# Moving a layer norm's GpSimd work, the turning of its rows and three small products inside a four-layer recurrent tower

## The chip, the cores and the metric

One core of a Trainium2 chip runs the whole kernel in one launch. The metric is device microseconds; lower is better. The kernel before took 751.99 us in the median of three runs (748.63 to 754.51).

## The reference, cut to what matters

A small language model: 8 sequences of 256 tokens, width 192. Embedded tokens pass a tower of four recurrent layers, then one linear-attention block, then a mixture of experts, each added to its input. The change lies in the tower alone. One layer is

```
h = layernorm(x) * g + b
u, v = split(h @ Win.T + b_in)
uc = causal depthwise convolution of u, 4 taps
delta, Bm, Cm = softplus(uc @ wd.T + bd), uc @ wB.T + bB, uc @ wC.T + bC
h_t = exp(-delta_t) * h_(t-1) + uc_t * Bm_t        # scan over the tokens
y_t = sum(h_t * C_t)                                # one number a token
x = x + (y * sigmoid(v)) @ wo.T + bo
```

All products are to be as exact as float32. The kernel splits each operand into a high part that TensorE takes in one pass and a low part (what the high part leaves), and adds products of the parts: five matmuls for each 128 output columns.

## The kernel before, in words

The 2048 tokens are cut into four chunks of 512, and the tower is a loop over 16 steps: step i handles layer l = i // 4 and chunk c = i % 4. The work of one chunk is spread over several steps, so that in step i the engines work on different chunks at once. Every engine has an instruction stream of its own, written out by hand, and runs it strictly in order; semaphores tie the streams together.

TensorE (line 906 on), in step i: the u products for chunk i (three groups of five matmuls, UA, UV and VA, into three PSUM tiles); the turning (transposing) of the next normalized rows, `pe_tr(i + 1)` at line 888, eight transposes into the PSUM tiles TP; row sums for chunk i-2; the output products of chunk i-2 (`op`, twenty matmuls); the other row sums, which end y; and the z products for chunk i-1 (BZ, ZA, BA, CA, CB, five groups of five), which give decay, input and read-out of the scan. In the third step of a layer (c = 2), if another layer follows, `pe_beta` (line 901) multiplies that layer's weights by the norm's shift: twelve matmuls with one output column, between the output products and the second sums.

ScalarE in step i: u and the convolution's first tap (lines 524 and 528), two sigmoids, the high part of the turned rows (409), the gate's high part (543), y (552), the convolution's high part (557), the decays (567), in some steps the high parts of the next layer's weights, and last the normalized rows of chunk i+2 (`act_ln`, line 393), which need rs and nb from GpSimd.

VectorE in step i: the other three taps (797, six instructions), the turned rows' low halves (602), x += output * y for chunk i-2 (821), the statistics of chunk i+2's rows (590, 595, tile mv), the scan's input (834), the scan (843), the read-out hc (850); then, by the step, one low part of the next layer's weights (227 and 231): u in c = 2, z in c = 3, o in c = 0. The sum with the beta products (`add_beta`, line 217) stands ahead of the x update in c = 2.

GpSimd in step i: the gate's two low halves (`low_gate`, lines 306 and 308), the convolution's two low halves (`low_conv`, 317 and 319: the first writes uclo, the second the lower rows of uchi), `pool_rs(i + 2)` (four instructions on tiles of 128 x 4: ve, nm, rs by a power, nb; lines 263 to 268), and x + bout (334).

So rows normalized at the end of step i are turned in step i+1 and enter the u products of step i+2.

Of the kernel before, what the change touches and what calls it, by code (L numbers as in the profile page):

```python
# [7 lines left out]
ALU = mybir.AluOpType  # L8
# [4 lines left out]
B, S, D, LAYERS, KC, V = 8, 256, 192, 4, 4, 8000  # L13
T = B * S
NT = T // P
H2 = 2
DH = D // H2
DB = D - P
PH = (P, DB)
# [19 lines left out]
STEPS = LAYERS * NC  # L39
# [4 lines left out]
G_, B_, BU, W0, CVB, BV, BD, W1, W2, W3, BBM, BCM, UB = range(13)  # L44
# [3 lines left out]
def blocks(nc, A, out, keep):  # L48

    with ExitStack() as ctx:  # L50
# [44 lines left out]
        pc = sb("pc", [P, LAYERS + 1, H2, NPC])  # L95
        bout = sb("bout", [P, D])
        widths = (("u", 2 * D), ("z", 3 * D), ("o", D))
        wst = {k: sb("wst_" + k, [P, H2, n]) for k, n in widths}
# [60 lines left out]
        s = {}  # L159
# [57 lines left out]
        def add_beta(dv, l):  # L217

            ub = pc[:, l, 0, UB:UB + 3]
            return dv.tensor_tensor(ub, MM[3][:, 8:11], ub, ALU.add)  # L220

        def low_w(dv, k, l):

# [12 lines left out]
        def _(pl):  # L236
# [74 lines left out]
            def low_conv(i):  # L311
                p = i % 2
                pl.wait_ge(s["ac_uchi"], i + 1)
                if i >= 2:
                    pl.wait_ge(s["pe_c"], 2 * (i - 1))
                hi, lo = uchi[:, p], uclo[:, p]
                pl.tensor_tensor(lo, uc[:, p, 0, :], hi[:, 0, :].bitcast(F32), ALU.subtract).then_inc(s["dv_uclo"], 1)
                pl.wait_ge(s["dv_uclo"], 2 * i + 1)
                pl.tensor_tensor(hi[DB:P, 1, :], uc[0:DB, p, 1, :], hi[0:DB, 1, :].bitcast(F32), ALU.subtract).then_inc(s["dv_uclo"], 1)
                pl.wait_ge(s["dv_uclo"], 2 * i + 2)  # L320

            for i in range(STEPS):
                c, l, p = i % NC, i // NC, i % 2
                if i:
                    low_gate(i)
                    low_conv(i)
                    pool_rs(i + 2)
                else:
                    low_conv(i)
                    low_gate(i)  # L330
                pl.wait_ge(s["ac_xn"], TPC * (i + 1))
                pl.wait_ge(s["dw_b"], 16 * (i // NC + 1))
                xx = X[:, TPC * c:TPC * (c + 1), :]
                pl.tensor_tensor(xx, xx, bout[:].unsqueeze(1).broadcast_to([P, TPC, D]), ALU.add).then_inc(s["bou"], 1)
# [400 lines left out]
        def _(dv):  # L735
# [50 lines left out]
            for i in range(STEPS + 2):  # L786
# [24 lines left out]
                if 2 <= i:  # L811
                    k = i - 2
                    kc = k % NC
                    dv.wait_ge(s["ac_y"], k + 1)
                    if c == 2 and l + 1 < LAYERS:
                        add_beta(dv, l + 1).then_inc(s["dv_phi"], 1)
                    dv.wait_ge(s["bou"], k + 1)
                    for t in range(TPC):
                        dv.wait_ge(s["pe_o"], 2 * k + t // 2 + 1)
                        xx = X[:, TPC * kc + t, :]  # L820
                        dv.scalar_tensor_tensor(out=xx, in0=OP[t // 2][:, (t % 2) * D:(t % 2 + 1) * D], scalar=y[:, t:t + 1],
                                                in1=xx, op0=ALU.mult, op1=ALU.add).then_inc(s["dv_x"], 1)
                if i:
                    dve_ln(dv, i + 2)
                if 1 <= i <= STEPS:
# [21 lines left out]
                    for h in range(H2):  # L847
# [4 lines left out]
                                                scalar=pc[r, k // NC, h, BCM:BCM + 1], in1=hs[r, h, :, 1:],  # L852
                                                op0=ALU.add, op1=ALU.mult).then_inc(s["dv_hc"], 1)
                if c == 2 and l + 1 < LAYERS:
                    low_w(dv, "u", l + 1)
                if c == 3 and l + 1 < LAYERS:
                    low_w(dv, "z", l + 1)
# [36 lines left out]
                    r = pe.transpose(TP[h][0:PH[h], t * P:(t + 1) * P], xn[:, j % 2, t, h * P:h * P + PH[h]], ident[:])  # L894
                r.then_inc(s["pe_t"], 1)

        def pe_beta(pe, l):
            pe.wait_ge(s["dw_u"], 16 * (l + 1))
            for n, c in enumerate((UA, UV, VA)):
                for h in range(H2):  # L900
                    r = pe.matmul(MM[3][:, 8 + n:9 + n], wst["u"][0:PH[h], h, c], pc[0:PH[h], l, h, B_:B_ + 1],
                                  start=(h == 0), stop=(h == 1))
            return r

        @block.tensor
        def _(pe):
            pe.wait_ge(s["ld_c"], 16)
            pe_beta(pe, 0).then_inc(s["pe_ph"], 1)
            pe.wait_ge(s["ident_ok"], 2)
            pe.wait_ge(s["pads"], 3)  # L910
            pe_tr(pe, 0)
            for i in range(STEPS + 2):
                l, c, p = i // NC, i % NC, i % 2
                if i < STEPS:
                    pe.wait_ge(s["dv_hlo"], 2 * (i + 1))
                    pe.wait_ge(s["lo_wu"], l + 1)
                    x = (hhi[:, p], hlo[:, p], ALL)
                    wu = whi["u"][l % 2], wlo["u"][l % 2]
                    if i >= 2:
                        pe.wait_ge(s["ac_dec"], 2 * (i - 1))  # L920
                        pe.wait_ge(s["dv_inp"], 2 * (i - 1))
                    five(pe, MM[0][:], *wu, UA, *x).then_inc(s["pe_u"], 1)
                    five(pe, MM[1][:], *wu, UV, *x).then_inc(s["pe_u"], 1)
                    if i >= 2:
                        pe.wait_ge(s["dv_hc"], 2 * (i - 2) + 1)
                    five(pe, MM[2][:], *wu, VA, *x).then_inc(s["pe_v"], 1)
                if i <= STEPS:
                    pe_tr(pe, i + 1)
                if i == 0:
                    pe.wait_ge(s["dv_phi"], 2)  # L930
                    for h in range(H2):
                        r = pe.transpose(MM[3][:, h * NS:(h + 1) * NS], slots1[:, h * P:(h + 1) * P], ident[:])
                    r.then_inc(s["pe_ph"], 1)
                if i == STEPS + 1:
                    pe_keys(pe, 0)
                    pe_tr(pe, STEPS + 2)
                if 2 <= i:
                    k = i - 2
                    def sums(tiles):
                        for t in tiles:  # L940
                            for h in range(H2):
                                r = pe.matmul(MM[3][:, t:t + 1], hc[0:PH[h], k % 2, h, t * P:(t + 1) * P], ones[0:PH[h], 0:1],  # L942
                                              start=(h == 0), stop=(h == 1))
                        return r

                    pe.wait_ge(s["dv_hc"], 2 * (k + 1))
                    sums((0, 1))
                    pe.wait_ge(s["dv_sglo"], 2 * (k + 1))
                    pe.wait_ge(s["lo_wo"], k // NC + 1)
                    for t in range(TPC):  # L950
                        if k >= 1 and t % 2 == 0:
                            pe.wait_ge(s["dv_x"], TPC * (k - 1) + t + 2)
                        r = five(pe, OP[t // 2][:, (t % 2) * D:(t % 2 + 1) * D], whi["o"][k // NC % 2], wlo["o"][k // NC % 2], slice(0, D),
                                 sghi[:, k % 3], sglo[:, k % 3], slice(t * P, (t + 1) * P), rows=True)
                        if t % 2:
                            r.then_inc(s["pe_o"], 1)
                    if c == 2 and l + 1 < LAYERS:
                        pe_beta(pe, l + 1)
                    sums((2, 3)).then_inc(s["pe_y"], 1)
                if i == STEPS + 1:  # L960
                    pe_keys(pe, 1)
                if 1 <= i <= STEPS:
                    k = i - 1
                    pe.wait_ge(s["dv_uclo"], 2 * (k + 1))
                    pe.wait_ge(s["lo_wz"], k // NC + 1)
                    x = (uchi[:, k % 2], uclo[:, k % 2], ALL)
                    z = whi["z"][k // NC % 2], wlo["z"][k // NC % 2]
                    if i == 1:
                        pe.wait_ge(s["dv_phi"], 4)
                    if i < STEPS:  # L970
                        pe.wait_ge(s["ac_u"], 2 * i + 1)
                    five(pe, MM[0][:], *z, BZ, *x).then_inc(s["pe_bz"], 1)
                    if k >= 1:
                        pe.wait_ge(s["ac_y"], k)
                    if c == 2 and l + 1 < LAYERS:
                        pe.wait_ge(s["dv_phi"], 5 + l)
                    five(pe, MM[3][:], *z, ZA, *x).then_inc(s["pe_z"], 1)
                    if i < STEPS:
                        pe.wait_ge(s["ac_sig"], 2 * i + 1)
                    five(pe, MM[1][:], *z, BA, *x).then_inc(s["pe_b"], 1)  # L980
                    if i < STEPS:
                        pe.wait_ge(s["ac_sig"], 2 * i + 2)
                    five(pe, MM[2][:], *z, CA, *x).then_inc(s["pe_c"], 1)
                    pe.wait_ge(s["ac_dec"], 2 * k + 2)
                    five(pe, MM[3][0:DB, :], *z, CB, *x).then_inc(s["pe_c"], 1)
# [881 lines left out]
```

## Time and profile before

| | us |
|---|---|
| median of three runs | 751.99 |
| the profiled execution's own time | 749.91 |
| its span, first to last instruction | 748.2 |
| TensorE busy | 641.3 (86%) |
| VectorE busy | 451.8 (60%) |
| ScalarE busy | 373.3 (50%) |
| GpSimd busy | 278.0 (37%) |

The tower fills the span from about 25 us to 333 us; attention and mixture follow. Busy time of TensorE counts matmuls at whichever of its two clocks was granted, 2.4 or 1.2 GHz: a stretch can be fully busy and still half as fast as it could be. The mean granted clock of the whole span is 0.916 of the full one. The profiled execution is 2.1 us below the median.

### The profile page before, as it was taken

Reading aid. Unit: us, or ns where it says so; the run is one execution under the profiler, and the core shown is the slowest. Engines: PE = TensorE matmul, PEld = TensorE weight load, DVE = VectorE, ACT = ScalarE, POOL = GpSimd, SP = SyncE. Lnnn points to the kernel's source line nnn. Section 1 sums busy time; section 2 is a strip of 40 time slices with the busy share of each in tenths; the row PEclk is TensorE's granted clock in tenths of the full one; section 3 lists DMA queues with packets and bytes.
Section 4 is the critical chain, followed back from the end, with each engine's and each line's share of the span. In section 5 each row is a group of like instructions: output and inputs, shape, how many; then the busy total and the mean of one; then the engine's idle time right before and its main releaser. Section 6 shows DMA issues by size and latency. Waiting matters only on the chain.

```text
span 748.2 us, 11308 instructions
## 1 busy us (share of the span) xinstructions
PE 641.3 (86%) x3966; PEld 550.2 (74%) x3966; DVE 451.8 (60%) x1067; ACT 373.3 (50%) x944; POOL 278.0 (37%) x286
## 2 busy tenths in 40 slices
PE   1469989999999899698776788787999799999996
PEld 1358878877788787587765777554777599999995
DVE  6697868799669597745775565344566233333333
ACT  1765755665655555635565778444556222222220
POOL 6886455646545556625574321122000011111110
PEclk9977969999789699979998899999899799999999
DMA  6600010001000000000000200042400179999972
GB/s 120 164 0 1 1 59 11 1 2 59 11 1 2 5 1 1 0 1 1 1 0 1 64 0 1 7 133 91 193 1 2 55 246 310 323 302 326 324 241 101
DMA packets 24064, 59.19 MB, mean 79 GB/s; under 512 B 5496, under 2 KB 13040, under 8 KB 24008
## 3 DMA queue, kind: packets, MB, share of 16 engines
q1 hardware_dynamic: 19616, 53.70, 22.3%
q0 software_dynamic: 4128, 4.57, 3.0%
q8 instruction: 32, 0.52, 0.3%
q10 hardware_dynamic: 264, 0.20, 0.1%
q14 instruction: 24, 0.20, 0.1%
HBM read 53.70 MB, written 1.57 MB: 74 GB/s over the span
## 4 chain that ended last, share of the span: by engine, by line
PE 58%; DVE 13%; POOL 11%; ACT 9%; issue 7%; DMA 2%; SPq 0%; POOLq 0%; DVEq 0%; ACTq 0%
PE mm L184 13%; PE mm L1752 8%; PE op L1770 6%; PE op L184 5%; PE mm L1758 5%; PE mm L942 4%; DVE uc L797 2%; PE op L1738 2%; ACT xn L393 2%; PE op L1740 2%; PE tp L894 2%; DVE sl2T L1587 1%; POOL nb L268 1%; POOL rs L266 1%; PE mm L1720 1%
## 5 line engine op out<-in xcount | busy, mean ns | idle before, releaser
L1608 DVE SCALAR_TENSOR_TENSOR ac<-mm,b1b,gl 128x128 f32<-128x128 f32 x128 | 36.0, 344 | 92.3 <-ACT gl L1475 92.3
L797 DVE SCALAR_TENSOR_TENSOR uc<-u,pc,uc 128x512 f32<-128x512 f32 (+1 forms) x96 | 75.5, 800 | 26.5 <-ACT uc L528 24.1
L1378 POOL DMA_DIRECT2D oall<-osb x30 | 20.8, 693 | 187.4 <-DVE osb L1600 187.4
L1475 ACT ACTIVATE gl<-mm,b1b 128x128 f32<-128x128 f32 x128 | 36.5, 368 | 97.7 <-PE mm L1758 97.7
L184 PE MATMUL mm<-uchi,whi_z 128*128 128x512 f32 (+1 forms) x160 | 72.4, 452 | 3.1 <-ACT dec L567 3.1
L393 ACT ACTIVATE xn<-X,nb,rs 128x192 f32<-128x192 f32 x80 | 37.3, 538 | 69.8 <-POOL nb L268 69.8
L184 PE MATMUL mm<-uchi,wlo_z 128*128 128x512 f32 (+1 forms) x160 | 69.5, 435 | 0.0
L1752 PE MATMUL mm<-sl2T,w1b 128*128 128x128 f32 x512 | 63.9, 279 | 1.5 <-DVE sl2T L1587 1.5
L1752 PEld LDWEIGHTS mm<-sl2T,w1b 128*128 128x128 f32 x512 | 62.6, 195 | 2.0 <-DVE sl2T L1587 1.9
L306 POOL TENSOR_TENSOR sglo<-sig,sghi 128x512 fp32r<-128x512 f32 x16 | 22.3, 1394 | 102.6 <-ACT sghi L543 102.6
L1770 PE MATMUL op<-w2b,ac 128*128 128x192 f32 x256 | 50.2, 339 | 0.2 <-DVE ac L1608 0.2
L894 PE MATMUL tp<-ident,xn 128*128 128x128 f32 (+1 forms) x160 | 23.4, 294 | 26.5 <-ACT xn L393 26.5
L184 PE MATMUL mm<-hhi,whi_u 128*128 128x512 f32 x96 | 41.4, 431 | 4.7 <-DVE hc L850 2.4
L942 PEld LDWEIGHTS mm<-ones,hc 128*128 128x128 f32 (+1 forms) x256 | 43.6, 213 | 1.6
L942 PE MATMUL mm<-ones,hc 128*128 128x1 f32 (+1 forms) x256 | 44.4, 268 | 0.0
L1770 PEld LDWEIGHTS op<-w2b,ac 128*128 128x128 f32 x256 | 40.7, 189 | 4.3 <-DVE ac L1608 0.7
L894 PEld LDWEIGHTS tp<-ident,xn 128*128 128x128 f32 (+1 forms) x160 | 18.4, 133 | 32.0 <-ACT xn L393 18.4
L184 PEld LDWEIGHTS mm<-uchi,whi_z 128*128 128x128 f32 (+1 forms) x160 | 32.6, 203 | 12.5 <-ACT dec L567 3.5
L843 DVE TENSOR_TENSOR_SCAN hs<-dec,inp 128x1028 f32<-128x1028 f32 x16 | 40.9, 2554 | 0.6
L184 PEld LDWEIGHTS mm<-uchi,wlo_z 128*128 128x128 f32 (+1 forms) x160 | 32.7, 204 | 10.5 <-issue 0.2
L184 PE MATMUL mm<-hhi,wlo_u 128*128 128x512 f32 x96 | 40.0, 416 | 0.0
L184 PE MATMUL op<-whi_o,sghi 128*128 128x192 f32 x128 | 38.8, 318 | 0.0
(277 smaller groups left out, 1705.9 us busy)
## 6 DMA issues: line engine op xcount, KB each, us to landing
w1b<-w SPq DMA_DIRECT2D x32, 768.0 KB, 8.6
w2b<-w SPq DMA_DIRECT2D x32, 384.0 KB, 4.7
wsl<-wsl SPq DMA_DIRECT2D x8, 576.0 KB
b2b<-b SPq DMA_DIRECT2D x32, 96.0 KB, 7.0
oall<-osb POOLq DMA_DIRECT2D x30, 96.0 KB, 7.2
wst_z<-wz SPq DMA_DIRECT2D x4, 576.0 KB, 5.6
wst_u<-wu SPq DMA_DIRECT2D x4, 384.0 KB, 3.5
out<-X SPq DMA_DIRECT2D x8, 192.0 KB, 1.9
```

Source lines behind the costliest of these rows:

```text
L184: r = pe.matmul(dst, x if rows else w, w if rows else x, start=(n == 0), stop=(n == 4))
L306: pl.tensor_tensor(lo, sig[:, 0, :], hi[:, 0, :].bitcast(F32), ALU.subtract).then_inc(s["dv_sglo"], 1)
L393: ac.activation(xn[:, j % 2, t, :], X[:, TPC * c + t, :], ACT.Identity, bias=nb[:, j % 2, t:t + 1], scale=rs[:, j % 2, t:t + 1]).then_inc( ...
L797: dv.scalar_tensor_tensor(out=o, in0=u[r, p, h, :, k:k + S], scalar=pc[r, l, h, W1 + k - 1:W1 + k], in1=o, op0=ALU.mult, op1=ALU.add).then ...
L843: dv.tensor_tensor_scan(flat(hs), flat(dec), flat(inp), 0.0, ALU.mult, ALU.add).then_inc(s["dv_scan"], 1)
L894: r = pe.transpose(TP[h][0:PH[h], t * P:(t + 1) * P], xn[:, j % 2, t, h * P:h * P + PH[h]], ident[:])
L942: r = pe.matmul(MM[3][:, t:t + 1], hc[0:PH[h], k % 2, h, t * P:(t + 1) * P], ones[0:PH[h], 0:1], start=(h == 0), stop=(h == 1))
L1475: ac.activation(gl[:, n % 2, c, :], MM[2 * (n % 2) + 1][:, c * P:(c + 1) * P], ACT.Gelu_apprx_tanh, bias=b1b[:, k, HID // P + c:HID // P + ...
L1608: dv.scalar_tensor_tensor(out=ac2[:, n % 2, c, :], in0=MM[2 * (n % 2)][:, c * P:(c + 1) * P], scalar=b1b[:, k, c:c + 1], in1=gl[:, n % 2, ...
L1752: pe.matmul(MM[2 * (n % 2) + half][:, cs], w1b[n][:, half * HID + c * P:half * HID + (c + 1) * P], x[:, 0], start=(c == 0), stop=False)
L1758: r = pe.matmul(MM[2 * (n % 2) + half][:, cs], w1b[n][rows, 2 * HID + c * P:2 * HID + (c + 1) * P], x[rows, 1], start=False, stop=(c == HI ...
L1770: r = pe.matmul(OP[n % 2][:, 0:D], ac2[:, n % 2, c, :], w2b[n][:, c, :], start=(c == 0), stop=(c == 3))
```

## The change

`pool_rs(i + 2)` moves, in all steps but the first, from behind `low_conv` to between its two instructions, with a wait for its own nb before the second. `pe_tr(i + 1)` moves from behind VA to between UV and VA. `pe_beta` is split into three parts of four matmuls, writes to TP[0] instead of MM[3], and moves behind BZ, ZA and BA of the same step's z products; `add_beta` reads it there, at the end of VectorE's step in c = 2 instead of ahead of the x update. New waits keep TP[0] in order: the beta products wait for the turned rows' low halves, and the turn in c = 3 waits for `add_beta`. No instruction is added or removed, and no DMA is moved.

```diff
             def low_conv(i):
 ...
                 pl.tensor_tensor(lo, uc[:, p, 0, :], hi[:, 0, :].bitcast(F32), ALU.subtract).then_inc(s["dv_uclo"], 1)
+                if i:
+                    pool_rs(i + 2)
+                    pl.wait_ge(s["pl_nb"], i + 3)
                 pl.wait_ge(s["dv_uclo"], 2 * i + 1)
 ...
                     low_gate(i)
                     low_conv(i)
-                    pool_rs(i + 2)
 ... VectorE
                     dv.wait_ge(s["ac_y"], k + 1)
-                    if c == 2 and l + 1 < LAYERS:
-                        add_beta(dv, l + 1).then_inc(s["dv_phi"], 1)
 ...
                 if c == 2 and l + 1 < LAYERS:
+                    dv.wait_ge(s["pe_ph"], 3 + l)
+                    add_beta(dv, l + 1).then_inc(s["dv_phi"], 1)
                     low_w(dv, "u", l + 1)
 ... TensorE
                     five(pe, MM[1][:], *wu, UV, *x).then_inc(s["pe_u"], 1)
+                if c == 3 and l + 1 < LAYERS:
+                    pe.wait_ge(s["dv_phi"], 5 + l)
+                if i <= STEPS:
+                    pe_tr(pe, i + 1)
+                if i < STEPS:
                     if i >= 2:
                         pe.wait_ge(s["dv_hc"], 2 * (i - 2) + 1)
                     five(pe, MM[2][:], *wu, VA, *x).then_inc(s["pe_v"], 1)
-                if i <= STEPS:
-                    pe_tr(pe, i + 1)
 ...
-                    if c == 2 and l + 1 < LAYERS:
-                        pe_beta(pe, l + 1)
                     sums((2, 3)).then_inc(s["pe_y"], 1)
 ...
-                    if c == 2 and l + 1 < LAYERS:
-                        pe.wait_ge(s["dv_phi"], 5 + l)
+                    beta = c == 2 and l + 1 < LAYERS
+                    if beta:
+                        pe.wait_ge(s["dw_u"], 16 * (l + 2))
+                        pe.wait_ge(s["dv_hlo"], 2 * (i + 2))
+                        pe_beta(pe, l + 1, 0)
                     five(pe, MM[3][:], *z, ZA, *x).then_inc(s["pe_z"], 1)
+                    if beta:
+                        pe_beta(pe, l + 1, 1)
 ...
                     five(pe, MM[1][:], *z, BA, *x).then_inc(s["pe_b"], 1)
+                    if beta:
+                        pe_beta(pe, l + 1, 2).then_inc(s["pe_ph"], 1)
```

The first layer's beta products, at the kernel's start, also write TP[0], and the first turn waits until they are read (`lo_wu`).

## Rows read from the trace of the kernel before

**Rows 1.** The page: granted TensorE clock in 40 equal slices of the span.

```profile
PEclk9977969999789699979998899999899799999999
```

**Rows 2.** Windows, turn to turn: span, busy (instructions) by engine, clock, DMA share, GB/s.

```profile
62.50:82.40 19.90, 19.87 (x96) 16.82 (x97) 14.66 (x28) 14.33 (x23) 8.54 (x9) 0.83 0.00 0
82.40:99.50 17.10, 15.09 (x85) 12.54 (x84) 14.74 (x27) 8.96 (x17) 12.11 (x9) 1.00 0.01 1
99.50:120.70 21.20, 21.20 (x84) 18.12 (x85) 14.74 (x27) 12.48 (x21) 8.54 (x9) 0.68 0.15 52
120.70:136.20 15.50, 15.14 (x86) 12.56 (x84) 13.21 (x25) 8.44 (x15) 10.65 (x9) 1.00 0.05 14
136.20:283.00 146.80, 140.40 (x696) 117.15 (x696) 118.34 (x210) 88.27 (x145) 78.32 (x72) 0.88 0.03 10
300.30:317.60 17.30, 11.64 (x69) 9.78 (x69) 13.50 (x25) 10.28 (x17) 10.44 (x9) 0.93 0.00 0
```

**Rows 3.** Waits of TensorE and ScalarE, 40 to 345 us: total, times, longest (us).

```profile
PE tp L894 <- ACT xn L393: 14.5, 9, 5.7
ACT xn L393 <- POOL nb L268: 56.4, 13, 6.8
```

**Rows 4.** Chain that ended last, steps 14 and 15: start, us, what.

```profile
281.56 1.41 ACT xn L393 x3
...
293.32 1.30 POOL uchi L319
294.71 2.11 POOL ve L263
...
298.88 1.41 ACT xn L393 x3
```

**Rows 5.** Timeline, step 7, VectorE and GpSimd: start, us, engine, line, operation, tiles.

```profile
166.07 0.36 DVE L595 BATCH_NORM_AGGREGATE mv<-st 128x2 f32<-128x6 f32 x4
166.58 0.23 POOL L263 TENSOR_SCALAR ve<-mv 128x4 f32<-128x4 f32 x1 [0.34 <-DVE mv L595]
167.09 1.03 POOL L266 TENSOR_TENSOR rs<-ve,mhalf 128x4 f32<-128x4 f32 x1
167.76 2.30 DVE L843 TENSOR_TENSOR_SCAN hs<-dec,inp 128x1028 f32<-128x1028 f32 x1
168.20 1.85 POOL L268 TENSOR_TENSOR nb<-nm,rs 128x4 f32<-128x4 f32 x1
171.42 1.63 DVE L227 TENSOR_TENSOR wlo_z<-wst_z,whi_z 128x1152 fp32r<-128x1152 f32 x1
```

**Rows 6.** Timeline of ScalarE from step 7 into step 8.

```profile
170.09 1.86 ACT L393 ACTIVATE xn<-X,nb,rs 128x192 f32<-128x192 f32 x4 [4.81 <-POOL nb L268]
172.56 0.82 ACT L528 ACTIVATE uc<-u,pc 128x512 f32<-128x512 f32 x1
177.06 1.05 ACT L543 CAST sghi<-sig 128x1024 fp32r<-128x1024 f32 x1
```

**Rows 7.** Timeline, step 6: nb, x + bout and the scan.

```profile
149.41 0.20 POOL L268 TENSOR_TENSOR nb<-nm,rs 128x4 f32<-128x4 f32 x1
149.57 1.85 POOL L334 TENSOR_TENSOR X<-X,bout 128x768 f32<-128x768 f32 x1
149.72 3.85 DVE L843 TENSOR_TENSOR_SCAN hs<-dec,inp 128x1028 f32<-128x1028 f32 x1
```

**Rows 8.** Timeline, step 7: the convolution's taps and the gate's low halves.

```profile
155.99 6.37 DVE L797 SCALAR_TENSOR_TENSOR uc<-u,pc,uc 128x512 f32<-128x512 f32 x6
158.87 1.28 POOL L306 TENSOR_TENSOR sglo<-sig,sghi 128x512 fp32r<-128x512 f32 x1 [7.45 <-ACT sghi L543]
160.22 1.60 POOL L308 TENSOR_TENSOR sghi<-sig,sghi 64x512 fp32r<-64x512 f32 x1
```

**Rows 9.** Costliest groups of VectorE, 120.7 to 136.2 us (step 5): busy us, mean ns.

```profile
L797 DVE SCALAR_TENSOR_TENSOR uc<-u,pc,uc 128x512 f32<-128x512 f32 (+1 forms) x6 | 4.4, 744 | 0.1
```

**Rows 10.** Windows: beta with sums; z after it; z without; a stall; another.

```profile
140.57:143.59 3.02, 3.02 (x22) 2.87 (x20) 2.77 (x4) 1.72 (x3) 1.23 (x1) 1.00 0.00 0
143.59:151.06 7.47, 7.47 (x26) 5.68 (x26) 5.51 (x16) 5.45 (x10) 6.99 (x9) 0.77 0.00 0
87.90:93.83 5.93, 5.93 (x27) 4.54 (x27) 5.79 (x16) 2.89 (x5) 5.53 (x6) 1.00 0.00 0
97.49:100.28 2.79, 0.78 (x7) 0.78 (x8) 0.00 (x1) 2.66 (x6) 1.82 (x2) 1.00 0.00 0
299.06:300.34 1.28, 0.00 (x0) 0.00 (x1) 0.00 (x0) 1.28 (x4) 1.10 (x1) 1.00 0.00 0
```

More of the change, by code:

```diff
@@ L219, in add_beta @@
             ub = pc[:, l, 0, UB:UB + 3]
-            return dv.tensor_tensor(ub, MM[3][:, 8:11], ub, ALU.add)
+            return dv.tensor_tensor(ub, TP[0][:, 0:3], ub, ALU.add)
         def low_w(dv, k, l):
@@ L895, in pe_tr, with pe_beta @@
                 r.then_inc(s["pe_t"], 1)
[L897 to L902, printed above, removed]
+        def pe_beta(pe, l, n):
+            for h in range(H2):
+                r = pe.matmul(TP[0][:, n:n + 1], wst["u"][0:PH[h], h, (UA, UV, VA)[n]], pc[0:PH[h], l, h, B_:B_ + 1],
+                              start=(h == 0), stop=(h == 1))
             return r
@@ L907, in _ @@
             pe.wait_ge(s["ld_c"], 16)
-            pe_beta(pe, 0).then_inc(s["pe_ph"], 1)
+            pe.wait_ge(s["dw_u"], 16)
+            for n in range(3):
+                r = pe_beta(pe, 0, n)
+            r.then_inc(s["pe_ph"], 1)
             pe.wait_ge(s["ident_ok"], 2)
             pe.wait_ge(s["pads"], 3)
+            pe.wait_ge(s["lo_wu"], 1)
             pe_tr(pe, 0)
```

## The prediction

> **What bounds the kernel now.** The page's clock line is read first [rows 1]: the clock is granted in full for most of the span, but in the tower, its first 333 us, it dips again and again. The windows then cut the tower from one turn of the rows to the next [rows 2]. A step of the same work takes 15.5 us in one place and 21.2 in another. At the full clock it holds 15.1 us of TensorE work; the 17.1 us step holds as much and 2.0 us of idling. The 21.2 us step has no idle time: its clock is 0.68, so 6.1 us of it are matmuls at 1.2 GHz. The waits say what TensorE idles for [rows 3]: the turn waits for xn of ScalarE (14.5 us in nine times), and xn waits for nb of GpSimd (56.4 us in thirteen). The chain shows the loop behind it [rows 4]: xn, u, sigmoids, gate, GpSimd's four low halves, then ve, held for 2.1 us where it takes 0.23 elsewhere, then nm, rs, nb and the next xn, 17.3 us after the last one. So TensorE's 15.1 us is not the only limit: this loop takes 17.3, and where it makes the turn late, the clock falls.
>
> What held ve was the scan. In step 7 nb, 0.20 us when alone [rows 7], took 1.85 and ended with the scan [rows 5]; in step 6 the scan, 2.3 us, took 3.85 since x + bout had begun first [rows 7]. GpSimd's instructions and VectorE's that read two tiles of SBUF wait for each other here.
>
> The clock is lost in two ways. A turn that came 2.0 us late was followed at once by half clock [rows 2, 10]; one that came 1.28 us late was not. And the twelve beta products with eight sums, 3.0 us of one-column matmuls, were followed by z products in 7.5 us instead of 5.9 [rows 10]; the first layer's lost 2.8 us in the same place (19.9 us for a step of 15.1 and 1.8 for beta) [rows 2].
>
> **The change, part by part.** *Pool's rs.* Between mv's end and the scan's start lie 1.33 us; ve starts 0.15 us after mv, and nb 1.62 us after ve [rows 5]. So with GpSimd free for it at mv, nb is ready 0.45 us after the scan has begun and is held until the scan ends, as in step 7. Only where the scan's input waits that long for BA does nb slip through. What the move saves is thus not the whole of 3 us but what now follows the scan: nm, rs, and nb with their gaps, 1.6 us. In numbers: xn's end to the scan's end is 282.97 to 296.82, 13.85 us [rows 4]; nb comes with the scan's end, xn takes 1.9 [rows 6]; the loop becomes **15.75 us**, 0.6 above TensorE's own.
>
> uchi and x + bout are queued behind pool_rs and go behind the scan (1.3 and 1.85 us [rows 4, 7]); the first is wanted by z only in the next step, so nobody waits for it. But they take the port until 3.25 us after the scan, gaps included, and the next convolution, which needs it, may start 1.9 + 1.43 (xn's end to the first tap's) = 3.33 us after the scan [rows 6]. This fits by 0.1. A weight's low part put between them does not: that of z takes 1.3 us (1.63 with a wait [rows 5]), so the convolution after c = 3 starts some 1.1 late; that of o, a third as wide, costs 0.4. A late convolution can also meet the gate's low halves: six taps take 4.4 us alone [rows 9] and took 6.37 with two of them [rows 8], 1.0 us each.
>
> Where nb does slip through, uchi starts just ahead of the scan and holds it by up to 1.3 us; that occurs in c = 2, where TensorE has the last word.
>
> By the trace, rs itself does not hold the scan: it ran 0.36 us into a scan that took its usual 2.30 [rows 5]. The Trainium skill, page "SBUF — State Buffer", section "SBUF: two separate sides", has it that whichever of the two starts first keeps the pair for its whole instruction; by that each scan would start 0.36 us later, some 5 us over thirteen steps. The sum goes by the row.
>
> *The turn ahead of VA.* It asks for xn five matmuls, 1.2 us (5.93 for 25 [rows 10]), earlier, and VA now stands behind it. TensorE's work is the same; what changes is that VA no longer covers 1.2 us of xn's lateness, but covers hc's. y comes 1.2 us later after the turn, which hides behind taps and low halves (7.3 us). I cost it at nothing; without that cover it is 1.2 us a step, the price in a rival below.
>
> *Beta.* Twelve products at 3.02/20 = 0.15 us are 1.8 us [rows 10], no longer in one stretch with the sums, so I take the half-clock stretch behind them as gone. y comes 1.8 us sooner in c = 2; BA's end comes 1.2 later, and the scan with it. add_beta now stands behind the scan and hc, with the low part of u and the next taps behind it, and the turn in c = 3 waits for it: an estimate of 0.4 us. Ends for beta: nothing gained (the clock falls all the same, 19.9) to 2.8 gained.
>
> *The rest.* The new waits on landed weights and on the first layer's sums fall where TensorE idles for the first rows anyway; no DMA and no queue position of one changes, so SyncE's queue is as before.
>
> **The sum**, by step, at full clock. c = 2: 15.1 + 1.8 + 0.4 = 17.3. c = 3: 15.75 + 1.0 (the sigmoids run early there and one low half meets the taps) = 16.7. c = 0: 15.75 + 1.1, and from nothing to 1.2 more if the taps meet a low half: 17.4. c = 1: 15.75 + 0.4 = 16.1. Together 67.5, against 73.7 in the first layer (19.9, 17.1, 21.2 and 15.5 [rows 2]). The rest to the fifteenth step repeats it: two more layers took 146.8. So 220.5 - 3 x 67.5 = 18.0 us saved. The two steps ahead of the last, without weights, go from 17.3 to 15.75: 3.1. Step 1 has the first gain alone: 1.6. The last turn now waits 5.7 us (17.3 less 11.6 busy [rows 2]) and is followed by half clock; it will wait less: from 0 to 4, I take 1. That makes 23.7.
>
> Against it stands the clock. The turn that ends c = 0 will be late by 17.4 - 15.1 = 2.3 us (1.7 to 2.9), between the 1.28 that did no harm and beyond the 2.0 that did. A fall there makes the c = 1 step 21.2 long instead of 16.1: 5.1. I take it in one or two of the three layers, 7.6. Saved: 16.1 us of the profiled 749.9; the median lies 2.1 above, so 752.0 - 16 = **736 us**. With no fall it is 728.
>
> The Trainium skill, page "TensorE: Matmul & The Clock Gate", section "HAM oscillation — how this bites in real kernels", warns only of idle gaps longer than any here but the tower's last; by that no turn would cost the clock and the time is 728. The trace disagrees: half clock followed 2.0 us of idling at once, with low activity behind it.
>
> **Rivals.** *The clock holds at every late turn*: 728. For it speaks the harmless 1.28 us, against it the 2.0. *TensorE alone bounds it*: nb slips ahead of the scan everywhere, nothing collides. Then 17.3 + 3 x 15.1 = 62.6 a layer, 32.7 saved, 1.6 in step 1, 4.4 in the two steps, 4 at the end: 709. Against it stands the 0.45 us.
> *The clock falls in every layer*: 3 x 5.1 of the 23.7 go: 744. The 21.2 us step of now, slow after 2.0 us, speaks for it.
> *Nothing changes*: the change does not free xn. Step 7 speaks for it: GpSimd stood idle for mv there [rows 5], so an earlier place in its queue gives nothing, and the turn's move leaves VA's 1.2 us uncovered in 15 steps, 18 us. 746 to 752.
> *Slower*: the taps meet the gate's low halves in every step, not in two of four. A loop of 15.75 + 2.0 makes each turn 2.6 us late, past the 2.0, so the clock falls in every second step (after a slow one the loop has caught up): 21.2 and 16.7 in turn, 18.95 against 18.2 over 15 steps: 11 us slower, 763. It decides from 2.0 us of lateness in more than one step a layer; for it speaks that the fit is 0.1 us.
>
> **Chances.** Forecast (one or two falls, 733 to 739) 0.35; the clock holds 0.15; every layer falls 0.18; TensorE alone 0.10; nothing 0.12; slower 0.10. The range of 719 to 750 leaves out the last, TensorE alone's own figure and the edge of "nothing". What a measurement can tell from no change is about 1%, 7.5 us: faster, below 744.5, are the forecast, the clock that holds, TensorE alone and two thirds of the falls in every layer, 0.72; same 0.19; slower 0.09.
>
> **What would show it.** Right: nb ends with the scan, xn follows within 0.1 us; GpSimd's uchi stands behind the scan; z in c = 2 without half clock; steps of 16 to 17 us; half clock left mostly behind late turns of c = 0. Wrong: steps of 15.1 (the loop is not the limit), nb held by another instruction, or half clock in two steps of a layer.

## The result, and the profile after

The changed kernel takes **717.08 us**, the median of four runs (714.68 to 722.91), against 750.96 (748.63 to 754.51) for the kernel before on the same chip: a ratio of 0.9556, with an interval of 0.9481 to 0.9631. That is 4.4% faster, 19 us below the forecast of 736, and just below the stated range of 719 to 750. Here and below, ratios are taken from runs in the chip's faster state alone, so a ratio can differ a little from that of the two medians. The profiled execution took 714.68 us, with a span of 713.0 where before it was 748.2, so the two spans differ by 35.2 us.

First the page of the changed kernel, the granted TensorE clock in 40 equal slices of the span, against [rows 1]:

```profile
PEclk9988999999999999999989999995999799999999
```

From slice 5 on the dips inside the tower, which now ends at 303 us (slice 17), are gone. The windows, turn to turn, show the same. The columns are those of [rows 2]: span, busy time (instructions) of PE, PEld, DVE, ACT and POOL, the clock, the DMA share, GB/s. Here they are for c = 2, 3, 0 and 1 of the first layer, then for two layers in one row, then for the last two tower steps:

```profile
61.70:78.90 17.20, 17.01 (x98) 14.38 (x97) 14.39 (x27) 13.51 (x22) 11.79 (x10) 1.00 0.00 0
78.90:94.40 15.50, 15.13 (x84) 12.58 (x84) 14.89 (x28) 9.73 (x18) 9.51 (x10) 1.00 0.01 2
94.40:110.90 16.50, 15.16 (x85) 12.62 (x85) 15.50 (x27) 10.48 (x18) 12.04 (x10) 1.00 0.20 67
110.90:126.50 15.60, 15.11 (x85) 12.58 (x85) 13.44 (x25) 10.38 (x18) 10.51 (x10) 1.00 0.04 13
126.50:256.00 129.50, 124.76 (x696) 104.30 (x696) 116.36 (x210) 88.10 (x145) 87.54 (x73) 1.00 0.04 12
...
271.60:287.20 15.60, 12.82 (x75) 10.75 (x75) 13.39 (x25) 10.34 (x17) 10.17 (x10) 1.00 0.00 0
287.20:303.20 16.00, 15.55 (x80) 13.27 (x80) 9.17 (x19) 4.53 (x10) 4.86 (x5) 0.89 0.00 1
```

A layer is 64.8 us (17.2, 15.5, 16.5, 15.6) where it was 73.7, and the two layers behind it take 129.5 where they took 146.8. The clock is full in all of them. TensorE's busy time in a step without beta is 15.1 us as before; what shrank is its idling and the time that its matmuls spent at 1.2 GHz.

The waits from 40 to 312 us, against [rows 3] (engine, what waits, for what: us in total, times, longest):

```profile
ACT xn L395 <- POOL nb L268: 48.7, 13, 4.5
PE tp L896 <- ACT xn L395: 10.3, 12, 2.8
```

xn still waits for nb thirteen times, and the turn for xn twelve times, but for 10.3 us in all where it was 14.5. What changed is where GpSimd makes nb. The timeline of step 5 after (start, duration, engine, line, operation, tiles) answers to [rows 5]:

```profile
120.56 0.37 DVE L597 BATCH_NORM_AGGREGATE mv<-st 128x2 f32<-128x6 f32 x4
121.17 0.23 POOL L263 TENSOR_SCALAR ve<-mv 128x4 f32<-128x4 f32 x1
...
121.68 1.03 POOL L266 TENSOR_TENSOR rs<-ve,mhalf 128x4 f32<-128x4 f32 x1
122.25 2.30 DVE L843 TENSOR_TENSOR_SCAN hs<-dec,inp 128x1028 f32<-128x1028 f32 x1
122.79 1.75 POOL L268 TENSOR_TENSOR nb<-nm,rs 128x4 f32<-128x4 f32 x1
124.58 1.86 ACT L395 ACTIVATE xn<-X,nb,rs 128x192 f32<-128x192 f32 x4 [3.67 <-POOL nb L268]
124.62 1.30 POOL L322 TENSOR_TENSOR uchi<-uc,uchi 64x512 fp32r<-64x512 f32 x1
125.99 1.82 POOL L336 TENSOR_TENSOR X<-X,bout 128x768 f32<-128x768 f32 x1
```

ve, nm and rs are done when the scan has run 0.46 us; nb, the last of the four, is held for 1.75 us and ends with the scan (124.54 and 124.55). xn follows within 0.1 us. uchi and x + bout stand behind the scan.

In c = 2 it is the other way about, as the prediction said. There the scan's input waits for BA, nb comes first, and uchi, begun just ahead of the scan, makes it last 3.08 us for 2.30:

```profile
73.61 0.20 POOL L268 TENSOR_TENSOR nb<-nm,rs 128x4 f32<-128x4 f32 x1
73.89 1.29 POOL L322 TENSOR_TENSOR uchi<-uc,uchi 64x512 fp32r<-64x512 f32 x1
74.25 3.08 DVE L843 TENSOR_TENSOR_SCAN hs<-dec,inp 128x1028 f32<-128x1028 f32 x1
```

The chain that ended last in the changed kernel, steps 14 and 15 (start, us, what), against [rows 4]:

```profile
254.55 1.42 ACT xn L395 x3
...
270.13 1.42 ACT xn L395 x3
...
283.51 1.72 POOL nb L268
...
285.71 1.42 ACT xn L395 x3
```

From xn to xn it is 15.58 us, where it was 17.32. The loop through GpSimd still sets these steps, and it is now 0.5 us longer than TensorE's own work.

### The profile page after: what moved, and what is told of

Same layout as the page of the kernel before. It is cut to its first block, busy times and chain, and to the rows that moved or that the text cites. A ratio compares the mean times of both kernels' runs of the same rounds, so it can differ in the third digit from the quotient of the medians.

```text
span 713.0 us, 11309 instructions
## 1 busy us (share of the span) xinstructions
PE 613.1 (86%) x3966; PEld 525.7 (74%) x3966; DVE 450.8 (63%) x1067; ACT 372.6 (52%) x944; POOL 290.6 (41%) x286
## 4 chain that ended last, share of the span: by engine, by line
PE 58%; DVE 19%; ACT 8%; POOL 7%; issue 6%; DMA 2%; SPq 0%; DVEq 0%; ACTq 0%; POOLq 0%
PE mm L184 13%; PE mm L1764 8%; PE op L1782 7%; PE op L184 5%; PE mm L1770 5%; DVE uc L799 4%; PE mm L949 4%; ACT xn L395 2%; PE op L1750 2%; PE tp L896 2%; PE op L1752 2%; DVE sl2T L1599 2%; POOL nb L268 1%; PE mm L1732 1%; DVE hs L843 1%
## 5 line engine op out<-in xcount | busy, mean ns | idle before, releaser
L799 DVE SCALAR_TENSOR_TENSOR uc<-u,pc,uc 128x512 f32<-128x512 f32 (+1 forms) x96 | 77.9, 825 | 18.1 <-ACT uc L530 15.9
L184 PE MATMUL mm<-uchi,whi_z 128*128 128x512 f32 (+1 forms) x160 | 66.2, 413 | 5.2 <-ACT dec L569 5.2
L184 PE MATMUL mm<-uchi,wlo_z 128*128 128x512 f32 (+1 forms) x160 | 63.7, 398 | 0.0
L306 POOL TENSOR_TENSOR sglo<-sig,sghi 128x512 fp32r<-128x512 f32 x16 | 23.6, 1476 | 65.5 <-ACT sghi L545 65.4
L949 PEld LDWEIGHTS mm<-ones,hc 128*128 128x128 f32 (+1 forms) x256 | 39.1, 187 | 2.7
L896 PEld LDWEIGHTS tp<-ident,xn 128*128 128x128 f32 (+1 forms) x160 | 17.8, 133 | 30.4 <-ACT xn L395 16.5
L336 POOL TENSOR_TENSOR X<-X,bout 128x768 f32<-128x768 f32 x16 | 39.7, 2479 | 1.3
L843 DVE TENSOR_TENSOR_SCAN hs<-dec,inp 128x1028 f32<-128x1028 f32 x16 | 39.1, 2444 | 0.6
L949 PE MATMUL mm<-ones,hc 128*128 128x1 f32 (+1 forms) x256 | 39.0, 247 | 0.0
L184 PEld LDWEIGHTS mm<-uchi,whi_z 128*128 128x128 f32 (+1 forms) x160 | 28.4, 178 | 13.0 <-ACT dec L569 5.6
L1770 PE MATMUL mm<-sl2T,w1b 64*128 64x128 f32 x512 | 37.7, 287 | 0.0
```

The source lines that it names most:

```text
L184: r = pe.matmul(dst, x if rows else w, w if rows else x, start=(n == 0), stop=(n == 4))
L799: dv.scalar_tensor_tensor(out=o, in0=u[r, p, h, :, k:k + S], scalar=pc[r, l, h, W1 + k - 1:W1 + k], in1=o, op0=ALU.mult, op1=ALU.add).then ...
L843: dv.tensor_tensor_scan(flat(hs), flat(dec), flat(inp), 0.0, ALU.mult, ALU.add).then_inc(s["dv_scan"], 1)
L1770: r = pe.matmul(MM[2 * (n % 2) + half][:, cs], w1b[n][rows, 2 * HID + c * P:2 * HID + (c + 1) * P], x[rows, 1], start=False, stop=(c == HI ...
```

## The experiments

Theory A, the prediction's, has it that GpSimd's move shortens the loop, and that part of it is given back by collisions at the SBUF port (one of the two engines waiting for the other, as in [rows 5, 7]) and by the clock falling after late turns. Its rivals for the surprise were that the turn or beta's split gains by itself, since both touch TensorE's clock (B), and that nb ahead of the scan, at 0.20 us, would have been better still (C). Each ratio is to runs of the kernel before on the same chip; their medians are 753.50, 751.40 and 752.29 us for the three groups of experiments.

**One part alone.** Three kernels make one of the three edits in the kernel before.

`e_pool`, GpSimd's rs only:

```
 pl.tensor_tensor(lo, uc[:, p, 0, :], ...)
+if i:
+    pool_rs(i + 2)
+    pl.wait_ge(s["pl_nb"], i + 3)
...
 low_conv(i)
-pool_rs(i + 2)
```

> The kernel before with the GpSimd move alone. Theory: the loop of xn, gate, low halves, rs and back is the limit, and it is shortened from 17.3 to 15.7 us by this part alone; the half-clock stretches behind late turns go, those behind the twelve beta products stay (about 7 us in three layers). 724 us, between 718 and 731. Rival, the parts work only together: over 738, with half clock still behind late turns.

Measured: 721.77 us (719.01 to 722.73), ratio 0.9566 (0.9522 to 0.9609). That is the ratio of the whole change, within the intervals, and inside the theory's range. Its windows, for the same steps as above:

```profile
61.70:80.00 18.30, 18.30 (x98) 15.56 (x96) 14.66 (x28) 13.76 (x22) 11.26 (x10) 0.91 0.00 1
80.00:94.90 14.90, 14.90 (x85) 12.67 (x84) 14.62 (x27) 9.50 (x18) 9.83 (x9) 1.00 0.00 1
94.90:110.90 16.00, 15.44 (x86) 12.52 (x85) 14.85 (x27) 10.14 (x17) 11.51 (x10) 1.00 0.21 69
110.90:126.50 15.60, 15.17 (x85) 12.55 (x84) 13.42 (x25) 10.29 (x18) 10.48 (x10) 1.00 0.05 14
...
287.20:307.00 19.80, 19.80 (x79) 17.19 (x80) 9.10 (x19) 5.23 (x11) 2.97 (x6) 0.66 0.00 1
```

The half clock behind beta is still there (c = 2: 18.3 us, clock 0.91), yet the layer is 64.8 us as with the whole change: what c = 2 loses, c = 3 and c = 0 give back, since there the loop and not TensorE had the last word. Only the last step keeps a loss (19.8 against 16.0), where the wait for the last turn is 3.8 us instead of 2.8 and the half clock after it lasts longer (a clock of 0.66 for the step, and of 0.89 in the changed kernel).

`e_turn`, the transposes ahead of VA only:

```
+if i <= STEPS:
+    pe_tr(pe, i + 1)
 five(pe, MM[2][:], *wu, VA, *x).then_inc(s["pe_v"], 1)
-if i <= STEPS:
-    pe_tr(pe, i + 1)
```

> The kernel before with the turn ahead of the last u products alone. Theory: xn comes as late as before and the turn asks for it 1.2 us sooner, so the waits grow and the clock falls as before: 751 us, 746 to 757. Rival, five 512-column matmuls behind the turn keep the clock up: 735 us or less, with full clock after waits of 2 us and more.

Measured: 753.03 us (747.48 to 754.96), ratio 0.9988 (0.996 to 1.0015): nothing, as its theory had it. The rival had part of the clock right. Its windows, c = 3, 0 and 1 of the first layer and the two layers behind it:

```profile
81.80:100.30 18.50, 15.13 (x84) 12.59 (x84) 15.53 (x27) 10.84 (x19) 11.94 (x10) 1.00 0.00 1
100.30:118.80 18.50, 16.75 (x85) 13.84 (x85) 15.33 (x26) 10.43 (x18) 10.84 (x9) 0.91 0.18 59
118.80:136.10 17.30, 15.12 (x85) 12.60 (x85) 13.70 (x26) 10.40 (x18) 10.43 (x9) 1.00 0.04 11
136.10:280.00 143.90, 128.26 (x697) 106.53 (x697) 120.65 (x210) 88.36 (x145) 80.63 (x72) 0.98 0.03 11
```

The clock is far better than in [rows 2] (0.91 and not 0.68 in c = 0), and these steps are no shorter in sum: 18.5, 18.5 and 17.3 against 17.1, 21.2 and 15.5, so 54.3 against 53.8. What the clock gives back, TensorE idles away: over the two layers it is busy 128.3 us where it was 140.4, and the stretch is only 2.9 us shorter (143.9 against 146.8), in the shortest of the ten runs.

`e_beta`, beta's products between the z products only:

```
-if c == 2 and l + 1 < LAYERS:
-    pe_beta(pe, l + 1)
...
+    pe_beta(pe, l + 1, 0)
 five(pe, MM[3][:], *z, ZA, *x).then_inc(s["pe_z"], 1)
+    pe_beta(pe, l + 1, 1)
```

> The kernel before with the beta products alone moved between the z products. Theory: the half-clock stretches in the third step of three layers go (2.8, 1.5 and 2.8 us), the late turns and what follows them stay: 744 us, 740 to 748. Rival, the loop gives the time back one step later: 749 to 753.

Measured: 752.39 us (746.12 to 758.57), ratio 0.9973 (0.994 to 1.0007): nothing. The theory of 744 missed, and the rival, 749 to 753, came true. The kept trace is of the longest of the ten runs (758.57 us) and is not read here. So B falls for each of the two alone.

**Two of the three.** `e_turn_beta` is the change without GpSimd's move, `e_pool_turn` without beta's, `e_pool_beta` without the turn's; each diff is two of the three above.

> The changed kernel without the GpSimd move (turn and beta products moved). Theory: as beta alone, 744 us, 739 to 749, since rs is still behind both low halves and the turns are late. Rival, turn and beta carry the gain: below 730.

> The changed kernel without the move of the beta products. Theory: half clock behind the beta products comes back in three layers: 724 us, 720 to 729. Rival, beta had no part in it: 717.

> The changed kernel without the move of the turn. Theory: the turn's place is worth nothing, as the loop sets the steps: 717 us, 714 to 721. Rival, with the sums right behind the turn instead of VA the clock falls after the 1.3 us wait in each layer: 727 or more.

Measured: without GpSimd's move 749.16 us (744.26 to 758.34), 0.9936 (0.9905 to 0.9968). Without beta's 728.44 (719.19 to 728.71), 0.9683 (0.965 to 0.9715). Without the turn's 724.33 (723.99 to 726.83), 0.9638 (0.9601 to 0.9675). The first, just above its theory's range, says that the two TensorE edits together are worth about 0.6% by themselves (0.3 to 1.0). The second lies in its theory's range (720 to 729), and the third between its theory (714 to 721) and its rival (727). Both came out a little slower than GpSimd's move alone, which no theory here foretold. Their profiled executions have, like `e_pool`, a last step of 19.9 us at half clock, and layers a little longer: from xn to xn 65.5 us without the turn's and 65.7 and 65.9 without beta's, where `e_pool` and the change have 64.8. That is 1.3 and 1.9 us in two layers, a part of the difference in the ratios. The profiled execution of `e_pool_turn` (719.19 us) is 9 us below the other four of its runs, so it can't show what those lost.

So the whole change and GpSimd's move were run again side by side, as `t_after` and `t_pool`, unedited.

> The changed kernel as it is, beside the GpSimd move alone on the same chip. Theory now: the loop sets every step of a layer, so turn and beta products add nothing there; what they add is a shorter wait and less half clock at the tower's last turn: 0 to 8 us ahead of the GpSimd move alone. Rival: no difference at all beyond 2 us, or behind it.

> The GpSimd move alone, beside the changed kernel: 0.951 to 0.961 of the kernel before by the theory that the loop is all, 4 us or more behind the changed kernel only if the clock of single stretches counts.

Measured: 720.79 us (713.75 to 726.69), 0.9572 (0.9528 to 0.9615), against 722.71 (716.73 to 724.29), 0.9605 (0.957 to 0.9641). The intervals overlap, so theory and rival are not told apart: what turn and beta add to GpSimd's move is some tenths of a per cent or nothing.

**nb ahead of the scan.** `n_nb_first` lets nb through: the scan waits for it, and GpSimd's work behind nb waits for the scan.

```
 VectorE, ahead of the scan:
+if k and i < STEPS:
+    dv.wait_ge(s["pl_nb"], i + 3)
 GpSimd, behind pool_rs:
 pl.wait_ge(s["pl_nb"], i + 3)
+pl.wait_ge(s["dv_scan"], i)
```

> The changed kernel in which the scan waits for nb, and the second low half for the scan. Theory: nb is held by the scan in all steps but c = 2; ahead of it the scan comes 0.6 us later and nb 1.7 to 1.9 us sooner, the loop falls below TensorE's 15.1 us, and steps of 15.5, 16.4 and 15.6 us become 15.1 to 15.4: 710 us, 706 to 713. Rival, VectorE is the limit and the later scan costs 0.6 us a step: 720 to 726.

Measured: 747.81 us (744.28 to 754.61), 0.9955 (0.9922 to 0.9988). Nearly all of the gain is lost, though nb takes 0.20 us; neither the theory (706 to 713) nor the rival (720 to 726) foresaw that. Its timeline, where c = 3 goes over into c = 0, nb first and the rest in order of time:

```profile
167.32 0.20 POOL L268 TENSOR_TENSOR nb<-nm,rs 128x4 f32<-128x4 f32 x1
...
167.65 2.30 DVE L846 TENSOR_TENSOR_SCAN hs<-dec,inp 128x1028 f32<-128x1028 f32 x1 [0.51 <-POOL nb L268]
...
171.45 2.87 POOL L337 TENSOR_TENSOR X<-X,bout 128x768 f32<-128x768 f32 x1
...
172.58 8.02 DVE L800 SCALAR_TENSOR_TENSOR uc<-u,pc,uc 128x512 f32<-128x512 f32 x6
...
176.31 1.26 POOL L306 TENSOR_TENSOR sglo<-sig,sghi 128x512 fp32r<-128x512 f32 x1 [1.98 <-ACT sghi L546]
177.65 1.62 POOL L308 TENSOR_TENSOR sghi<-sig,sghi 64x512 fp32r<-64x512 f32 x1
```

nb at 167.32 lets xn go 2.4 us earlier than the scan's end (169.95) would, and u and the taps with it. They arrive while x + bout runs and still run when the gate's low halves come: six taps last 8.02 us, where they take 4.4 alone [rows 9]. The costliest groups from 60 to 288 us name it too (busy us, mean ns | idle before). The taps of `n_nb_first`:

```profile
L800 DVE SCALAR_TENSOR_TENSOR uc<-u,pc,uc 128x512 f32<-128x512 f32 (+1 forms) x76 | 86.6, 1154 | 6.0 <-ACT uc L531 4.1
```

and of the changed kernel:

```profile
L799 DVE SCALAR_TENSOR_TENSOR uc<-u,pc,uc 128x512 f32<-128x512 f32 (+1 forms) x84 | 64.2, 779 | 17.8 <-ACT uc L530 15.9
```

In the changed kernel the taps wait 17.8 us for ScalarE and then run nearly clear, 779 ns each; here they wait 6.0 and run into GpSimd, 1154 ns. C falls in the form tried here, with GpSimd's work behind nb waiting for the scan: the scan that holds nb also holds xn, and so keeps most of the taps behind GpSimd's x + bout.

`n_nb_gate` adds a wait that keeps the gate's low halves off the taps; `n_gate` puts that wait alone into the changed kernel.

```
 low_gate: pl.wait_ge(s["ac_sghi"], i + 1)
+pl.wait_ge(s["dv_conv"], 6 * (i + 1))
```

> The scan waits for nb (as in the earlier run), and the gate's low halves wait for the convolution's taps. Theory: that run lost 31 us because taps, x + bout and the gate's low halves met (taps of 7.9 us in place of 4.5); without the low halves among them taps take at most 6.4 and steps 15 to 16.8: 716 to 726. Rival, the scan's later start is the loss: 740 or more as before.

> The changed kernel with the gate's low halves waiting for the taps. Theory: in the changed kernel they hardly meet (taps of 4.5 to 4.6 us in all but one step of a layer), so nothing changes: 714 to 721. Rival, the predicted meeting of 1.0 us a step is there unseen and its removal gains: 710 or less.

Measured: `n_nb_gate` 727.5 us (721.83 to 729.36), 0.9686 (0.9651 to 0.972); `n_gate` 721.38 (715.03 to 727.77), 0.9624 (0.9582 to 0.9667). The same group of taps in `n_nb_gate`:

```profile
L801 DVE SCALAR_TENSOR_TENSOR uc<-u,pc,uc 128x512 f32<-128x512 f32 (+1 forms) x84 | 80.9, 976 | 5.8 <-ACT uc L532 3.5
```

With the gate kept off, the taps go from 1154 to 976 ns, and 20 of the 31 us that `n_nb_first` lost come back (727.5, just above the theory's 716 to 726, and far from the rival's 740). The rest is in line with x + bout, which still meets the taps; no run here takes x + bout away, so that part is argued. In the changed kernel the same wait changes neither the taps (778 ns in `n_gate`) nor any step by more than 0.2 us: there the gate's low halves did not hold them.

**A turn as late as predicted.** `x_late` puts three normalizations into an unused tile ahead of xn in c = 0, by the expectation about 1.4 us; xn then started 1.6 us after them.

```
 act_ln, c == 0:
+for t in range(3):
+    ac.activation(late[:], X[:, TPC * c + t, :], ACT.Identity,
+                  bias=nb[:, j % 2, t:t + 1], scale=rs[:, j % 2, t:t + 1])
```

> The changed kernel with three more normalizations into a scratch tile ahead of xn in the first step of each layer, about 1.4 us, so that the turn of the next step waits some 2.7 us instead of 1.3. Theory of the prediction, a wait beyond 2.0 us is followed by half clock: 3 x (1.4 + 5), 736 us. Rival, the five matmuls behind the turn keep the clock: 3 x 1.4, 721 us.

Measured: 731.55 us (729.14 to 733.15), 0.972 (0.968 to 0.9761), between the theory's 736 and the rival's 721. Its windows of c = 1 in the three layers:

```profile
111.80:129.00 17.20, 16.74 (x85) 13.84 (x85) 13.48 (x25) 10.46 (x18) 9.34 (x10) 0.90 0.01 3
...
179.70:196.80 17.10, 16.68 (x84) 13.78 (x84) 13.49 (x25) 10.40 (x18) 9.29 (x10) 0.90 0.01 2
...
247.60:268.60 21.00, 21.00 (x85) 18.16 (x86) 13.42 (x25) 11.16 (x19) 10.14 (x9) 0.67 0.00 1
```

The turn waits 2.9 us, and half clock follows in each layer. But it costs 1.6, 1.5 and 5.4 us over the 15.6 of the changed kernel, not 5.1 each: in two of three the full clock is back after 3.4 us (a clock of 0.90 over 17.2 us: 2 x 0.10 x 17.2). Together 8.5, with 1.6 more in each c = 0 step (18.0): 13.3 us. The ratios of `x_late` and the change differ by 0.0164 of 752, 12.3; the two profiled spans differ by 16.9, and the half clock in the last tower step is longer too in that trace (13.7 us against 3.4).

## Why the prediction was half right

By its own terms, from the two profiled executions (us saved, predicted and measured):

```
step 1 (to the turn of step 2)       1.6    0.8
three layers at full clock          18.0   26.2
steps 14 and 15                      3.1    3.5
last step of the tower               1.0    2.0
clock falls                         -7.6    0
behind the tower                     0      2.8
sum                                 16.1   35.2 (rounded)
```

**What held.** The loop was read rightly. Outside c = 2, nb is held until the scan ends; xn follows it; the loop is 15.6 us, predicted 15.75, and shows by itself in steps 14 and 15. c = 2 came out at 17.2, predicted 17.3, at full clock. rs does not hold the scan, which took 2.30 us with rs 0.46 us inside it. `e_pool` shows the cause: the move of GpSimd's four instructions, alone, has the whole gain, to within some tenths of a per cent. That the turn's move and beta's are each worth nothing alone is shown by `e_turn` and `e_beta`. The sum had taken VA's 1.2 us as covered, and given beta the half clock behind it; `e_pool` shows that the second term is not additive, since a slower c = 2 is caught up in c = 3.

**The step that failed** is the one that priced the collisions after the scan. In the prediction's terms these are "1.0 (the sigmoids run early there and one low half meets the taps)" for c = 3; "from nothing to 1.2 more if the taps meet a low half" for c = 0, of which the 17.4 takes 0.55; and the 0.4 for the low part of o in c = 1. Measured were 15.5 for c = 3 (predicted 16.7), 16.4 to 16.5 for c = 0 (17.4) and 15.6 for c = 1 (16.1), over a loop of 15.6: all three terms came to about nothing. With the loop itself 0.15 shorter, that is some 2.7 us a layer, 8.2 in three. The 1.1 for the low part of z in c = 0 was nearly right: that step is 0.9 over the loop. So it was not that nothing met. In the changed kernel, from c = 3 into c = 0 (VectorE and GpSimd in the order of time):

```profile
93.86 1.34 DVE L227 TENSOR_TENSOR wlo_z<-wst_z,whi_z 128x1152 fp32r<-128x1152 f32 x1
93.93 2.96 POOL L336 TENSOR_TENSOR X<-X,bout 128x768 f32<-128x768 f32 x1
95.85 5.39 DVE L799 SCALAR_TENSOR_TENSOR uc<-u,pc,uc 128x512 f32<-128x512 f32 x6 [0.65 <-ACT uc L530]
100.63 1.76 POOL L306 TENSOR_TENSOR sglo<-sig,sghi 128x512 fp32r<-128x512 f32 x1 [3.73 <-ACT sghi L545]
```

and in c = 3:

```profile
79.84 4.53 DVE L799 SCALAR_TENSOR_TENSOR uc<-u,pc,uc 128x512 f32<-128x512 f32 x6
84.02 1.49 POOL L306 TENSOR_TENSOR sglo<-sig,sghi 128x512 fp32r<-128x512 f32 x1 [5.05 <-ACT sghi L545]
```

The low part of z takes the port first, x + bout ends at 96.89, and the first tap is held for about a microsecond: 5.39 us for the six, 0.99 over the 4.4 of [rows 9] and close to the 1.1 predicted. But the low half of the gate comes at 100.63, when the last tap has already begun (100.49), so GpSimd waits for VectorE (1.76 us for 1.28), not the other way about. In c = 3 it is the same (sglo comes during the last tap and takes 1.49; the taps took 4.53). I had put the low half ahead of a tap, from a step of the kernel before in which two low halves lay inside the taps [rows 8]. `n_gate` bears this out: keeping the two apart changes nothing. The low part of o takes 0.54 us, and the six taps behind it took 4.59, 0.2 over the 4.4.

**The falls followed from that step.** The turn that ends c = 0 was to be 2.3 us late; it is 1.3 us late (16.4 less 15.1), beside the 1.28 of [rows 10] that did no harm, and the clock stayed full in all three layers. So the clock did what the rival at 728 said, but because the turns were less late, and not because it holds at late ones: `x_late` makes the turn 2.9 us late, and half clock comes back in every layer. What a wait of 2.3 us would have done no run here shows. The price of a fall was off as well: 1.6, 1.5 and 5.4 us in `x_late`, where the prediction had 5.1 for each.

**The smaller terms.** The last step of the tower gained 1.0 us more. Behind the tower, where no instruction differs, the profiled execution is 2.8 us shorter (409.8 against 412.6 us); its half-clock stretches lie elsewhere there. The windows behind the tower, before and after:

```profile
335.60:748.20 412.60, 355.51 (x2582) 312.75 (x2582) 194.66 (x586) 184.66 (x636) 87.14 (x97) 0.94 0.39 124
303.20:713.00 409.80, 352.70 (x2582) 309.90 (x2582) 193.41 (x586) 184.32 (x636) 87.21 (x97) 0.95 0.39 124
```

As many matmuls keep TensorE busy for 2.8 us less, so the difference lies in the speed of its matmuls and not in its idling. The prediction had put this part at nothing, and no run isolates why the stretches moved.

**Readings that were off.** A clock of 0.68 over 21.2 us does not mean that 6.1 us are matmuls at 1.2 GHz: it is some 13.6 us of them (2 x 0.32 x 21.2), which cost 6.1. The first layer's loss by beta is 3.0 and not 2.8 by the sum given (19.9 less 15.1 and 1.8). And TensorE has one more long idle gap than the tower's last, 9.3 us ahead of line 932 in the tower's first steps, which is no turn. No term of the sum hangs on these.

**The slower rival** had the taps meeting low halves in every step. That mechanism is real: `n_nb_first` brings it about, by letting nb through, together with x + bout, and gives some 30 us away. TensorE alone as the bound (709) failed for the reason given, the 0.45 us: outside c = 2 nb does not slip through, and where it was made to, it did not help.

**Left open:** why the change without beta's edit was slower (0.9683, 0.965 to 0.9715) than GpSimd's move alone beside it on the same chip (0.9605, 0.957 to 0.9641); without the turn's edit (0.9638, 0.9601 to 0.9675) it can't be told apart from that. Open too is what moved the half-clock stretches behind the tower.

## What to carry to other kernels

When two limits lie close together, time the loop that crosses the engines first: here half clock on TensorE cost only what exceeded the loop's slack, so an edit that smoothed the clock alone was worth nothing, and the one that shortened the loop nearly everything. Before pricing a collision of two engines, work out which of the two arrives first in the new order; the one that waits is the late one, and only one of them may be on the path. A short instruction held by a long one is not always a loss: freed, it can release work that collides further on.

## What the runs showed that was not expected

The half clock lasts for different times after the same wait. In `x_late` the same 2.9 us wait was followed by 3.4 us of it twice and by 13.6 us once; in `e_turn`, with VA's products right behind the turn, stretches that began at 100.5, 144.9 and 216.6 us lasted 3.4 us each, where the kernel before had 13.6, 3.4 and 6.9 us from within 0.3 us of the same times. Nor were the beta products always followed by it: in `e_turn` they stand with the sums as before, and no half clock followed them in the first layer (63.0 to 81.8 us, clock 1.00). What decides no run here settles.

The instruction that a scan holds need not be the longest beside it: rs, 1.03 us, began ahead of the scan and overlapped it by 0.46 us with neither slowed, and nb, 0.20 us, was held for all that was left of it. The Trainium skill, page "SBUF — State Buffer", section "SBUF: two separate sides", has the pair of ports kept for a whole instruction; the overlap of rs speaks against that for an instruction already under way, the hold of nb for it.
